# Four edge passes of a graph network: one tile in sixty-four is fetched row by row by SyncE

## The diff under test

In passes two to four, the last tile (`j == TQ - 1`) of quads 15, 31, ..., 191 isn't gathered by GpSimd. SyncE loads that tile's 128 source numbers into SBUF (`side_src`), reads them into registers sixteen at a time, and issues one transfer for each row, from the table into `side`, a pair of buffers of their own. That makes 12 tiles and 1536 transfers a pass. TensorE waits for these rows as well and takes that tile from `side`. In the second pass SyncE issues four groups of 16 rows ahead of the pass and then 16 rows after every second quad's reload of `keep_row`; in the third and fourth it issues all rows in one stretch, held back only by the two buffers. The first pass is unchanged.

```diff
...
         hot_lo = carve(QE).bitcast(BF16).rearrange("p (k j e) -> p k j e", k=2, j=TQ)
         hot_hi = carve(TQ * 64).bitcast(BF16).rearrange("p (k j e) -> p k j e", k=2, j=TQ)[:, :, :, 0:NT]
+        at = GQ * QE // 2 + 4 * QE + TQ * F + QE + TQ * 64
+        side = carve(2 * KV).rearrange("p (b w) -> p b w", b=2)
+        side_src = carve(2 * P)[0:1].bitcast(I32).rearrange("o (b e) -> o b e", b=2)
         weight_col = src_hi
         x_cols = acc_max[0:F1, 0:NPQ]
...
         turned_w, copied_w, prod_w, rhs_done = (sem(n) for n in ("turned_w", "copied_w", "prod_w", "rhs_done"))
         rows_in = sems("rows_in", GQ)
+        side_in = [sems(f"side_in{n}_", 2) for n in range(4)]
+        side_src_in = sems("side_src_in", 2)
         attr_in, rank_in, keep_in = sems("attr_in", GP), sems("rank_in", GP), sems("keep_in", GP)
         win_in = sems("win_in", GQ)
         pick_done, q_done = sem("pick_done"), sem("q_done")
...
                 self.n = n
                 self.same_done, self.agg_done, self.held, self.copied = (Signal(x, n * NQ) for x in edge_sems)
                 self.rows = n * NG * 16 * TQ
+            def landed(self, q):
+                return self.rows - 16 * ROWED * max(0, self.n - 1) * (q % GQ == GQ - 1) + 16 * (TQ * (q // GQ + 1)) - 16 * (
+                    sum(rowed(p) is not None for p in range(q % GQ, q + 1, GQ)) if self.n else 0)
+        EVERY, ROWED, STEP = 16, NQ // 16 - 1, 16
+        assert EVERY % GQ == 0 and STEP * EVERY // 2 == P
+        def rowed(q):
+            return q // EVERY if q % EVERY == EVERY - 1 and q // EVERY < ROWED else None
         passes = [Pass(n) for n in range(4)]
...
             wait(sp, deg_out, 16)
             sp.dma_start(r_wide, deg_row.rearrange("(o t) p -> o (t p)", o=1).to_broadcast([F, NP])).then_inc(deg_in_wide, 16)
+            def load_side_src(s, m):
+                if m < ROWED:
+                    t = (m * EVERY + EVERY - 1) * TQ + TQ - 1
+                    sp.dma_start(side_src[:, m % 2, :], a["src_tiles"][t:t + 1, :]).then_inc(side_src_in[m % 2], 16)
+            def fetch_rows(s, table, width, step):
+                m, part = step // (P // STEP), step % (P // STEP)
+                if m >= ROWED:
+                    return
+                if part == 0:
+                    wait(sp, side_src_in[m % 2], 16 * ((s.n - 1) * len(range(m % 2, ROWED, 2)) + m // 2 + 1))
+                    if m >= 2:
+                        wait(sp, s.agg_done, (m - 2) * EVERY + EVERY)
+                lo = part * STEP
+                _, node = nc.values_load_multi_w_load_instructions(side_src[0:1, m % 2, lo:lo + STEP], engines=[sp.engine],
+                                                                   min_val=0, max_val=NP - 1, skip_runtime_bounds_check_because=NODES)
+                for n in range(STEP):
+                    sp.dma_start(side[lo + n:lo + n + 1, m % 2, 0:width], table[bass.ds(node[n], 1), :]).then_inc(side_in[s.n][m % 2], 16)
+                if part == P // STEP - 1:
+                    load_side_src(s, m + 2)
+            AHEAD = 4
+            wait(sp, q_done, NQ)
+            for m in range(2):
+                load_side_src(passes[1], m)
+            for b in range(2):
+                wait(sp, x_outs[b], 16 * len(range(b, NC, 2)))
+                wait(sp, relu_outs[b], 16 * len(range(b, NC, 2)))
+            for step in range(AHEAD):
+                fetch_rows(passes[1], pair_table, PAIR, step)
             def second_pass(i, kind):
                 for h in range(GP):
                     g = i * GP + h
                     if not (static(i) and i == NG - 1):
                         wait(sp, scan_done, g * 2 + 2)
                         load_keep(sp, g + GP, h)
+                    fetch_rows(passes[1], pair_table, PAIR, g + AHEAD)
             rolled(sp, second_pass, COUNTED)
+            for m in range(2):
+                load_side_src(passes[2], m)
             for c in range(NC):
                 wait(sp, c_table, c + 1)
                 sp.dma_start(rows_of(ci_table, c, 0, F), half[:, c % 2, 0:len(tiles_of(c)), :]).then_inc(c_outs[c % 2], 16)
             sp.dma_start(weight_col[:], a["weight_cols"]).then_inc(s_weight, 16)
+            for b in range(2):
+                wait(sp, c_outs[b], 16 * len(range(b, NC, 2)))
+            for step in range(ROWED * P // STEP):
+                fetch_rows(passes[2], ci_table, F, step)
+            for m in range(2):
+                load_side_src(passes[3], m)
             for slot in range(NQ + 2):
                 for c in ripe(slot, 2):
                     store_h(sp, c)
+            for b in range(2):
+                wait(sp, d_outs[b], 16 * len(range(b, NC, 2)))
+            for step in range(ROWED * P // STEP):
+                fetch_rows(passes[3], h_table, F, step)
             for slot in range(NQ + 3):
                 for c in ripe(slot, 3):
                     store_out(sp, c)
...
-        def edge_pass_pool(pool, table, width, freed):
+        def edge_pass_pool(pool, table, width, freed, alone=False):
             for q in range(NQ):
                 k = q % GQ
                 wait(pool, freed, q - GQ + 1)
-                for j in range(TQ):
+                for j in range(TQ if alone or rowed(q) is None else TQ - 1):
                     t = q * TQ + j
                     pool.indirect_dma_start(rows[:, k, j, 0:width], None, table,
                                             bass.IndirectOffsetOnAxis(ap=src_idx[:, t:t + 1], axis=0)).then_inc(rows_in[k], 16)
...
             pool.wait_ge(s_src, 16)
             for b in range(3):
                 wait(pool, kv_outs[b], 16 * len(range(b, NC, 3)))
-            edge_pass_pool(pool, kv_table, KV, msg_done)
+            edge_pass_pool(pool, kv_table, KV, msg_done, alone=True)
             for b in range(2):
                 wait(pool, x_outs[b], 16 * len(range(b, NC, 2)))
                 wait(pool, relu_outs[b], 16 * len(range(b, NC, 2)))
...
                     here = bass.ds(at[j], P) if j else slice(0, P)
                     mm = pe.matmul(out[0:nrow, here], left(j), right(j), start=(j == 0), stop=(j == TQ - 1), skip_group_check=True)
                 return mm
+            def side_landed(s, q):
+                m = rowed(q)
+                if m is not None:
+                    wait(pe, side_in[s.n][m % 2], 16 * P * (m // 2 + 1))
+            def tile_rows(q, j, lo, hi):
+                m = rowed(q) if j == TQ - 1 else None
+                return rows[:, q % GQ, j, lo:hi] if m is None else side[:, m % 2, lo:hi]
             s0 = passes[0]
...
             s1 = passes[1]
             def turn_rows(q, i, k):
-                wait(pe, rows_in[k], s1.rows + (i + 1) * 16 * TQ)
+                wait(pe, rows_in[k], s1.landed(q))
+                side_landed(s1, q)
                 wait(pe, scan_done, q - 1)
                 for j in range(TQ):
-                    tr = pe.transpose(bank[k % 2][0:F, j * P:(j + 1) * P], rows[:, k, j, F:PAIR], ident[:])
+                    tr = pe.transpose(bank[k % 2][0:F, j * P:(j + 1) * P], tile_rows(q, j, F, PAIR), ident[:])
                 tr.then_inc(turn_done, 1)
             def back(q, k):
...
             def sums(q, k, at):
                 wait(pe, s1.same_done, q + 1)
                 wait(pe, s1.copied, q)
-                window(bank[2], F, at, lambda j: rows[:, k, j, 0:F], lambda j: same[:, k % 2, j, :]).then_inc(s1.agg_done.sem, 1)
+                window(bank[2], F, at, lambda j: tile_rows(q, j, 0, F), lambda j: same[:, k % 2, j, :]).then_inc(s1.agg_done.sem, 1)
             def count(q, k):
                 for _, n, half_of in count_of(q, k):
...
                 at = offsets(q)
                 wait(pe, s.same_done, q + 1)
-                wait(pe, rows_in[k], s.rows + (i + 1) * 16 * TQ)
+                wait(pe, rows_in[k], s.landed(q))
+                side_landed(s, q)
                 wait(pe, s.copied, q - 1)
-                window(bank[2 + 2 * (k % 2)], F, at, lambda j: rows[:, k, j, 0:F], lambda j: same[:, k % 2, j, :]).then_inc(s.agg_done.sem, 1)
+                window(bank[2 + 2 * (k % 2)], F, at, lambda j: tile_rows(q, j, 0, F), lambda j: same[:, k % 2, j, :]).then_inc(s.agg_done.sem, 1)
             pair_of_banks = ((bank[0], bank[1]), (bank[5], bank[6]))
...
                     q = i * GQ + k
                     if not (static(q) and q == NQ - 1):
                         picks(q + 1, i if k < GQ - 1 else i + 1, (k + 1) % GQ)
-                    wait(dve, rows_in[k], s0.rows + (i + 1) * 16 * TQ)
+                    wait(dve, rows_in[k], s0.landed(q))
                     wait(dve, q_done, q + 1)
                     dve.tensor_tensor(prod[:], quad(bank[2 + k % 2], F), rows[:, k, :, 0:F], ALU.mult).then_inc(prod_step, 1)
                     wait(dve, prod_step, q + 1)
...
         "tile_first": np.ascontiguousarray(tiles[:, 0]).reshape(1, et),
         "quad_first": np.ascontiguousarray(tiles[::TQ, 0]).reshape(1, et // TQ),
```

(1 more changed line is left out.)

## The computation

```python
src, dst = edge_index                      # 106250 edges, targets sorted; 6250 nodes, 96 features
x = layernorm(x + attention(x, src, dst, edge_attr))                       # layer 1
# layer 2: mean and max over the neighbours
agg_sum = segment_sum(x[src], dst)
agg_max = segment_max(relu(x @ W_pool + b_pool)[src], dst)
x = layernorm(x + leaky_relu(bn(x @ W_self1 + agg_sum / deg @ W_neigh1)
                             + bn(x @ W_self2 + agg_max @ W_neigh2)))
# layer 3: graph convolution
x = layernorm(x + (segment_sum((x * ci)[src], dst) * cj) @ weight + bias)
# layer 4: weighted convolution
agg = segment_sum((x @ W)[src] * edge_weight, dst)
x = layernorm(x + layernorm(agg + bias) * gamma + beta)
```

## The kernel as it stood

| | us |
|---|---|
| median of 3 runs | 5249.4 |
| the profiled execution, its own time | 5260.62 |
| its span in the trace | 5258.8 |
| PE busy | 2788.7 (53%) |
| DVE (VectorE) busy | 1977.7 (38%) |
| ACT (ScalarE) busy | 1357.1 (26%) |
| POOL (GpSimd) busy | 3203.8 (61%) |

### Profiler output for the unedited kernel

The page is one execution under the profiler, slowest core; times in us unless marked ns, Lnnn a source line. Parts: engine busy times, 40 slices in busy tenths (PEclk is TensorE's granted clock), DMA queues, the critical chain, the costliest instruction groups (busy, mean ns, idle before and its releaser), DMA issues.

```text
span 5258.8 us, 56816 instructions
## 1 busy us (share of the span) xinstructions
PE 2788.7 (53%) x15402; PEld 2412.5 (46%) x15402; DVE 1977.7 (38%) x4498; ACT 1357.1 (26%) x4318; POOL 3203.8 (61%) x3366
## 2 busy tenths in 40 slices
PE   5677767777756665666583543333334333333334
PEld 5565656666656665656562432222224322323223
DVE  3555555555655555555554111111113221112214
ACT  1121212112333333333343331111112221111113
POOL 4555555555446666666656666666665666666664
PEclk7778887777767777777785555555555555555555
DMA  6655555555532232232321111111112111111111
GB/s 179 159 146 140 144 140 139 139 143 142 134 91 82 83 83 82 83 83 83 83 68 39 35 34 35 35 35 35 35 34 48 35 34 34 36 35 35 34 35 45
DMA packets 337336, 409.95 MB, mean 78 GB/s; under 512 B 212208, under 2 KB 248675, under 8 KB 336941
## 3 DMA queue, kind: packets, MB, share of 16 engines
q0 software_dynamic: 133120, 245.58, 19.0%
q1 hardware_dynamic: 203917, 160.75, 11.4%
HBM read 386.26 MB, written 19.77 MB: 77 GB/s over the span
## 4 chain that ended last, share of the span: by engine, by line
another core or an unknown queue 41%; PE 20%; DVE 16%; issue 12%; POOL 4%; ACT 4%; DMA 1%; SPq 1%; ACTq 0%; DVEq 0%
PE bank L640 12%; POOL rows L548 3%; DVE same L1547 3%; DVE first_only L1248 2%; DVE same L1248 2%; DVE first_only L1385 2%; PE bank L654 2%; DVE prod L1317 1%; DVE score L1319 1%; DVE prod L1315 1%; PE bank L653 1%; PE bank L745 1%; ACT acc L931 1%; ACT acc L933 1%
## 5 line engine op out<-in xcount | busy, mean ns | idle before, releaser
L640 PE MATMUL bank<-same,rows 128*96 128x128 f32 x4992 | 1072.0, 388 | 1449.4 <-issue 522.2
L640 PEld LDWEIGHTS bank<-same,rows 128*96 128x96 f32 x4992 | 926.0, 248 | 1576.4 <-issue 880.4
L548 POOL DMA_INDIRECT rows<-kv_table,src_idx x832 | 790.2, 950 | 627.9 <-DVE msg L1327 373.3
L548 POOL DMA_INDIRECT rows<-pair_table,src_idx x832 | 786.7, 946 | 516.4 <-issue 208.5
L931 ACT COPY acc<-bank 96x511 f32 (+1 forms) x832 | 479.6, 576 | 2256.1 <-remote 1753.0
L548 POOL DMA_INDIRECT rows<-h_table,src_idx x832 | 788.3, 947 | 424.6 <-issue 232.4
L548 POOL DMA_INDIRECT rows<-ci_table,src_idx x832 | 784.9, 943 | 410.7 <-issue 238.2
L1248 DVE TENSOR_TENSOR same<-bank,rank_col 128x512 f32<-128x512 f32 x624 | 420.9, 677 | 984.2 <-remote 657.2
L1547 DVE TENSOR_SCALAR same<-iota_s,rank_col,src_hi 128x128 f32<-128x128 f32 x832 | 233.5, 360 | 897.9 <-remote 770.1
L640 PEld LDWEIGHTS bank<-same,msg 128*105 128x105 f32 x1664 | 274.4, 227 | 457.2 <-issue 263.5
L640 PE MATMUL bank<-same,msg 128*105 128x128 f32 x1664 | 302.8, 341 | 314.9 <-ACT acc L933 295.9
(11 more groups left out here) (170 smaller groups left out, 3183.1 us busy)
## 6 DMA issues: line engine op xcount, KB each, us to landing
first_only<-in_attr_cols SPq DMA_DIRECT2D x104, 384.0 KB
first_only<-q_table SPq DMA_DIRECT2D x832, 48.0 KB
first_only<-rank_rows SPq DMA_DIRECT2D x104, 256.0 KB
first_only<-keep_rows SPq DMA_DIRECT2D x104, 192.0 KB
rows<-kv_table,src_idx POOLq DMA_INDIRECT x832
rows<-pair_table,src_idx POOLq DMA_INDIRECT x832
rows<-ci_table,src_idx POOLq DMA_INDIRECT x832
rows<-h_table,src_idx POOLq DMA_INDIRECT x832
```

The lines of the kernel that those rows point to most:

```text
L548: pool.indirect_dma_start(rows[:, k, j, 0:width], None, table, bass.IndirectOffsetOnAxis(ap=src_idx[:, t:t + 1], axis=0)).then_inc(rows_in ...
L640: mm = pe.matmul(out[0:nrow, here], left(j), right(j), start=(j == 0), stop=(j == TQ - 1), skip_group_check=True)
```

## On the chip

Slower: a run takes 15.6% more time than it did.

The changed kernel takes 6067.99 us (median of 10 runs, 6060.85 to 6091.4) against 5252.38 us for the kernel before (10 runs on the same chips): 1.156 times as long, 95% interval 1.154 to 1.158, 816 us more. The profiled execution's span is 6074.2 us.

The account below looks back on a forecast made before the run. GpSimd's gathers were taken to set the pace: 15 + 15 + 8 - 8 = 30 us less, 5 us back, so 5224 us, taken as 5220 for fewer late landings; 8 in 10 between 5180 and 5330 us.

Parts of the forecast that it names:

- GpSimd sets the pace: Passes two to four: one gather every 1.25 us, 832 gathers need 1040 us; the third pass's other 146 us are buffer waits.
- A row costs SyncE 0.54 to 0.87 us: SyncE's row fetches: 69 to 111 us a tile against 91 us for sixteen quads; at the lower figure they hide.
- The way to the other side: Rows at 0.87 us or more: 111 us a tile; 5940 us with all three passes, 5460 with one; slower, chance 0.23.
- the keep rows: Second pass: 64 rows ahead of the first reload, about 35 us; the scan may stand still some 8 us once.
- Gathers saved: 12 gathers fewer a pass, 15.0 us of issue: 15 us counted for third and fourth each, 8 us for the second.
- The 5 us taken for the load on the queues: Extra load of SyncE's row transfers on the queues: 5 us given back from the 30 us saved.

## Review

### Why the prediction was wrong

**Main cause.** SyncE could not fetch 128 rows through registers in the time of sixteen quads while GpSimd gathers. From the start of one tile to the next it took 121 us in the third pass and 127 us in the fourth, both means, where sixteen quads give 91 us. TensorE therefore waited for those rows at all 12 tiles of each pass, 484 and 573 us in all, and GpSimd behind it. With GpSimd's gathers taken out of these passes the same 128 rows took 62 us (one run); with all of GpSimd's gathers put back and nobody waiting for SyncE's rows they took 218 to 223 us in the fourth pass. With the rows at addresses known beforehand, so one instruction for a row instead of three and no register loads, a tile took 52 to 84 us in these passes, nobody waited, and the kernel took 5222.9 us against 5219.1 us for the one before on that chip. How much of this last gain is due to the number of instructions, and how much to the register loads and the order of the rows, was not separated.

**That GpSimd sets the pace in the kernel before and a gather costs 1.25 us: right, but no longer so after.** The cadence of 1.25 us stayed. But the engine that set the pace changed, so 36 gathers fewer bought nothing: GpSimd waited behind TensorE for 382 and 450 us in the third and fourth pass.

**A row costs SyncE 0.54 to 0.87 us, and the lower figure will hold: this is the step that failed.** It was read from two groups of eight window loads of the first pass, 4.30 us at best and 6.92 us in a worse stretch, and the worse figure was put down to the first pass's load traffic, "gone later". GpSimd gathers in the first pass as well, and its rows in the trace of the kernel before point to it instead. The better group ran from 1320.95 to 1325.25 us, and GpSimd stood still for nearly the first half of it:

```profile
1322.87 0.95 POOL L548 DMA_INDIRECT rows<-kv_table,src_idx  x1 [3.60 <-DVE msg L1327]
```

The worse one ran from 1358.19 to 1365.11 us, and five gathers started in it:

```profile
1359.43 0.96 POOL L548 DMA_INDIRECT rows<-kv_table,src_idx  x1 [2.22 <-DVE msg L1327]
...
1364.46 0.95 POOL L548 DMA_INDIRECT rows<-kv_table,src_idx  x1 [0.30 <-issue]
```

Nor was that the worst; the same trace has a group of eight at 1.31 us each:

```profile
584.52 10.46 SPq L396 DMA_DIRECT2D first_only<-q_table  x8
```

So the figure to count with was the one beside gathers, since the later passes gather nearly all the time, and even 0.87 us was too low for 23 of the 24 tiles of the third and fourth pass. With the register loads counted in, a row cost 0.49 us with GpSimd idle (62 us for 128) and up to about 1.7 us with gathers running nearly on end. In the changed kernel GpSimd stood still for part of each tile; one of the third pass came to 0.96 us a row (122.3 / 128).

**The way to the other side was named in the right place and too cheap.** The prediction gave it as 111 us a tile and 5940 us if it held in all three passes, with 0.23 for any slowdown. Measured were 121 and 127 us from tile to tile in the third and fourth pass, and 345 and 409 us more for the passes. The number at hand, 0.87 us a row, already lay past the break-even of 91 / 128 = 0.71 us; one of the only two figures read said that the kernel would be slower. The form of that estimate was right: 12 tiles at 30 and 36 us over the 91 are about 360 and 430 us.

**In the second pass the keep rows, which SyncE reloads between the row transfers, were expected to cost 8 us once; they cost all along.** Sixteen rows and a reload took SyncE 12 to 13 us for every two quads, where the pass before gave 12.0 (1243.7 / 104). VectorE's scan waited 474 us for the reloads and the pass grew by 83 us. A slow stream delays also what stands behind it in the same queue.

**Gathers saved, 15 us in each of two passes and 8 in the third: not shown.** With rows from addresses known beforehand the trace has 1236.7, 1172.3 and 1171.0 us for the passes, 36 us less in all than the trace of the kernel before, but the kernel before was itself some 30 us faster on that chip, and on it the one takes 0.9995 times as long as the other (0.9956 to 1.0033). The 5 us taken for the load on the queues were too few where SyncE fetched rows that nobody used: there 1920 extra rows cost 44 us (27 to 61).

**What stays open.** Why SyncE is held up beside gathers. The runs took out the gathers' issue and their data together, so neither is singled out. In the changed kernel the slow stretch followed at 1.3 us after a gather's start and outlasted the last gather by 2 to 3 us at one pause, which doesn't decide it either. The Trainium skill's page "Perfetto Trace Analysis", in "DMA Instruction — HWDGE (DVE, Sync)", has a transfer instruction's reported time include a wait for the lock of the block that generates the descriptors, which would lengthen transfers. Here register operations of 37 ns grew to over 1 us as well; but since transfers of 225 ns are also recorded with 1 ns beside them, the record doesn't tell for sure which instruction was held, and such a wait isn't ruled out. The delay isn't a function of the gathers alone: with about 0.7 gathers a microsecond beside them, 128 rows that nobody waited for took 137 and 156 us early in the third pass and 220 to 226 us later in it. Nor was it found why the second pass grew by 16 us when SyncE took five tiles a pass and by 21 us when it fetched the rows of five tiles for nobody.

### What to carry to other kernels

Before work is handed to an engine that looks idle, divide the time it has by the number of instructions it will issue, and take the price of one from a stretch in which the busy neighbours run as they will then. Here the break-even was 0.71 us a row and the readings spanned it. Where a trace already has that engine's instructions, lay the neighbour's timeline beside the good and the bad stretch before naming a cause for the difference. In this kernel a row fetched through registers was three instructions, and SyncE, issuing them beside GpSimd's gathers, was a poor relief for GpSimd; what else stood in its queue, such as the next reload, was late too.

### What the hardware showed that was not expected

SyncE's instruction stream slows while GpSimd gathers. Its register operations are recorded at 37 and 29 ns, without exception in 750 us of a pass without gathers (1503 of each), and at up to 1.4 us with gathers, often near 0.7 us. In one tile the rate fell from 41 rows in 20 us with GpSimd standing still to 8 with gathers. The reverse effect was weak: GpSimd kept one gather every 1.25 us.
